# One stage in place of the first two of a decoder kernel: 4-bit round trip in natural order, context probabilities computed alongside

## The chip, the cores and the metric

One Trainium2 chip, all 8 NeuronCores, one launch. Each core owns half of one of the four sequences (128 of 256 tokens) and computes the early layers for the whole sequence. The metric is the device time of the slowest core in microseconds (us). Engines: PE is TensorE's matmul side and PEld its weight load, DVE is VectorE, ACT is ScalarE, POOL is GpSimd, SP is SyncE, which issues the DMAs.

## The reference, cut to what matters

The kernel computes two decoder layers of six steps each added to a residual. Only the first layer's three steps are touched, and one detail of the fifth step (attention over the context with rotary positions).

```python
x = x + attention(layernorm(x), w_qkv, b_qkv, w_out, b_out)     # 16 heads of 16
n = layernorm(x)                                                # the mixing step
query, key = ctx @ Wq.T + bq, ctx @ Wk.T + bk                   # of the context alone
x = x + n @ softmax(query @ key.T).T                            # mixes the 256 columns of n
w1, w2, w3 = (nf4_roundtrip(w) for w in (weight1, weight2, weight3))   # 704x256, 704x256, 256x704
n = layernorm(x)
x = x + (silu(n @ w1.T) * (n @ w2.T)) @ w3.T

def nf4_roundtrip(w):    # bf16
    # per block of 64 numbers: absmax; w/absmax goes to the nearest of 16 levels;
    # absmax minus the matrix's mean is itself rounded to 8 bits per group of 32 blocks;
    # result = level * restored scale
```

## The kernel before, in words

Every engine runs its own queue in program order, and semaphores tie the queues together. A stage ends with a barrier of all engines (`core.end_stage()`). Everything here is written out by hand: there is no scheduler; loops over "places" (`at` from FIRST to LAST) put the pieces in order.

**Stage 1, `stage_attention_0`** calls `small_head_attention` with `rope=False`. After layer norm (`norm`, turned to `normT`), q and k are projected, each is split into three bf16 parts (`high`, `remainder`, `middle`, `low`) that are transposed into `stacks`. For each of 16 heads PE makes scores (L401), DVE takes row maxima (L649), and these go through a transpose (L455), ACT and one DMA per 8 heads into the first row of the query stack. `shifted_scores` (L420) then multiply again with the shift inside, ACT takes the exponential (L548, `probT`), `values` (L438) sums four heads at a time, `turn_group` (L447) transposes, and `divide` (L656, L660) normalises into `norm`. At the end `turn(b, "att")` and `project(b, "out")` (L464, L473) and `add` (L730) give x1.

Between these pieces class `Nf4` does the 4-bit round trip of the three matrices. Each is loaded twice: once on 88 partitions (`raw`, one group of 32 blocks to a partition, for the maxima, L1035) and once turned (`turned`). Its 11 chunks of 352 or 512 columns each take: selection matmuls (L988) that spread the inverse absmax and the scale over rows, a multiply (L1101), an ACT copy (L1025), 15 threshold steps on DVE (L1073: one `tensor_scalar` that gives 0 or a level's difference), 15 matmuls with the identity that sum them in PSUM (L1004) and a multiply by the scale (`vector_back`, L1083). A DMA out (L913) and back in (L916) turns the scales of the third matrix.

**Stage 2, `stage_cross_ffn_0`**, after a barrier: projects the context (L1174), scores, softmax, transposes (L1193), normalises x1, mixes (L1205), adds (L1311), normalises again, and runs the feed-forward part: `upT` products (L1231, 48 matmuls with the high and the low part of the input), silu (L1276), product (L1338), high and low parts (L1280, L1343), then the down product (L1240, 24 matmuls) and the sum x3 (L1347). ACT widens the weights to fp32r (L1251). SP loads the third stage's weights (`MambaInputs.load`) here.

**Stage 4, `stage_cross_1`** calls the same `small_head_attention` with `rope=True`: 32 heads of 8, in 8 units of 4 heads. Score banks are PSUM 0, 1 and 5, `values(v)` handles two units (L438, 32 matmuls in the trace) at once, and their sums and their transposes share one bank that `divide` must have read.

## Time and profile before

| what | value |
|---|---|
| median of 3 runs | 415.2 us (414.25 to 416.03) |
| profiled execution, its own time | 414.7 us |
| its span (slowest core, core 1) | 412.9 us; the cores took 401.8 to 412.9 |
| PE busy | 317.7 us, 77% |
| DVE / ACT / POOL busy | 238.8 / 182.2 / 87.6 us |
| DMA | 34.34 MB, mean 83 GB/s |

The profiled execution lasts 1.8 us longer than its span. Stage 1 begins at 0 and its last instruction ends at 98.1; stage 2 runs from 99.2 to 133.2; stage 3 begins at 134.1. Stage 4 runs from 197.1 to 273.6. Busy shares are averages over stages; since the stages are separated by barriers, the time is the sum of the stages' lengths, and each has its own limit.

### The profile page before, as it was taken

How to read it: one execution, taken by the hardware profiler on the slowest of the kernel's cores; microseconds unless marked ns; L12 is line 12 of the kernel's file. 1: busy time of each engine (PE TensorE's matmuls, PEld its weight loads, DVE VectorE, ACT ScalarE, POOL GpSimd, SP SyncE). 2: the span in 40 equal slices, each digit the busy share in tenths (PEclk: the TensorE clock that was granted, in tenths of full speed). 3: DMA queues.
4: the chain of work that ended last, by engine and by line, in shares of the span. 5: the costliest groups of instructions: out<-in, count | busy, mean ns of one | idle time of the engine just before them, and what ended most of it. 6: DMA issues, size and time to landing. Idle time of an engine off the chain costs nothing. (4 is left out here: it accounts for less than half of the span.)

```text
span 412.9 us, 5671 instructions; the slowest of 8 cores (401.8 to 412.9 us)
## 1 busy us (share of the span) xinstructions
PE 317.7 (77%) x1960; PEld 236.7 (57%) x1960; DVE 238.8 (58%) x581; ACT 182.2 (44%) x367; POOL 87.6 (21%) x102
## 2 busy tenths in 40 slices
PE   1618799997566699597267897749689999769996
PEld 0407575634365587475144333337479999658885
DVE  3587998784333269534866850124777665287641
ACT  1134435503432397734343567301255655387541
POOL 1240000000000044700600000011357555113221
PEclk9967999999557599979555868776899999969999
DMA  6980000000830300000699300008300000089200
GB/s 152 201 203 9 2 0 3 2 0 7 256 131 1 89 0 2 1 2 0 194 295 353 134 2 2 0 4 364 134 1 2 2 0 2 1 268 385 111 2 13
DMA packets 14736, 34.34 MB, mean 83 GB/s; under 512 B 4250, under 2 KB 8138, under 8 KB 13588
## 3 DMA queue, kind: packets, MB, share of 16 engines
q1 hardware_dynamic: 14708, 33.98, 25.9%
q8 instruction: 16, 0.26, 0.3%
q14 instruction: 12, 0.10, 0.1%
HBM read 33.79 MB, written 0.16 MB: 82 GB/s over the span
## 5 line engine op out<-in xcount | busy, mean ns | idle before, releaser
L1004 PE MATMUL ps<-nf_steps,a_ident 128*128 128x352 bf16 (+1 forms) x165 | 33.9, 338 | 4.4 <-DVE ffn_up L1083 3.5
L98 POOL TENSOR_TENSOR row_rstd<-row_var,minus_half 128x2 f32<-128x2 f32 x6 | 4.2, 701 | 111.0 <-DVE row_var L88 111.0
L2103 ACT ACTIVATE a_prob<-ps,a_nmax 128x256 f32<-128x256 f32 x32 | 14.9, 470 | 23.8 <-DVE a_nmax L2169 23.8
L1004 PEld LDWEIGHTS ps<-nf_steps,a_ident 128*128 128x128 bf16 x165 | 15.2, 100 | 16.7 <-DVE ffn_up L1083 5.5
L649 DVE TENSOR_REDUCE x_nmax<-ps 128x2 bf16<-128x512 f32 x32 | 19.9, 684 | 7.4 <-PE ps L401 7.4
L1530 PE MATMUL ps<-m_ln_T,m_win 128*128 128x262 f32 x80 | 22.2, 428 | 0.0
L1073 DVE TENSOR_SCALAR nf_steps<-ffn_up 128x352 bf16<-128x352 bf16 x120 | 20.4, 243 | 0.0
L1781 DVE SCALAR_TENSOR_TENSOR m_acc<-ps,m_conv_w,m_acc 128x256 f32<-128x256 f32 x40 | 17.7, 478 | 4.6 <-ACT m_acc L1687 4.2
L548 ACT ACTIVATE x_probT<-ps 128x512 f32<-128x512 f32 x32 | 17.4, 595 | 6.0 <-PE ps L420 5.6
L2185 DVE TENSOR_TENSOR a_probT_low<-ps,a_probT_high 128x512 fp32r<-128x512 f32 x16 | 11.1, 692 | 15.4 <-ACT a_probT_high L2130 15.2
L1966 POOL TENSOR_TENSOR a_prob<-a_prob,a_inv 128x512 f32<-128x512 f32 x16 | 17.2, 1074 | 10.0 <-DVE a_inv L2176 10.0
L1530 PEld LDWEIGHTS ps<-m_ln_T,m_win 128*128 128x128 f32 x80 | 16.7, 216 | 2.9
L2001 PEld LDWEIGHTS ps<-a_hT,a_wq 128*128 128x128 f32 x128 | 16.4, 206 | 0.8 <-issue 0.5
L2001 PE MATMUL ps<-a_hT,a_wq 128*128 128x128 f32 x128 | 16.7, 288 | 0.0
L2320 POOL TENSOR_TENSOR e_gated<-e_gate,e_picked 128x512 f32<-128x512 f32 x8 | 10.0, 1246 | 30.3 <-ACT e_gate L2419 30.3
L2067 PE MATMUL ps<-a_wo,a_oT 128*128 128x256 f32 x64 | 16.3, 379 | 0.0
L1954 POOL CAST a_ident<-ident 128x128 bf16<-128x128 f32 x1 | 0.3, 291 | 68.4 <-POOLq L64 68.4
L2338 PE MATMUL ps<-e_weights_high,e_tT_high 128*128 128x512 f32 x32 | 14.6, 457 | 0.0
L2161 DVE TENSOR_TENSOR a_prod<-ps,a_wk_wv_rot 128x512 f32<-128x512 f32 x10 | 6.9, 689 | 12.3 <-PE ps L2001 6.6
L1482 POOL TENSOR_TENSOR m_conv<-m_acc 128x256 f32<-128x256 f32 x13 | 9.5, 728 | 20.9 <-DVE m_acc L1781 20.7
L420 PE MATMUL ps<-x_q_stacks,x_k_stacks 64*128 64x256 bf16 x64 | 11.3, 332 | 3.2 <-ACT x_probT L548 1.9
L1962 POOL TENSOR_TENSOR a_qT<-a_prod 128x512 f32<-128x512 f32 x8 | 10.7, 1340 | 11.9 <-DVE a_prod L2164 11.8
(390 smaller groups left out, 904.6 us busy)
## 6 DMA issues: line engine op xcount, KB each, us to landing
e_we<-in_experts SPq DMA_DIRECT2D x3, 1536.0 KB, 13.3
a_wq<-in_a_wq SPq DMA_DIRECT2D x8, 512.0 KB, 14.7
a_wo<-in_a_wo SPq DMA_DIRECT2D x8, 512.0 KB, 15.3
a_wq<-in_experts SPq DMA_DIRECT2D x2, 1536.0 KB, 10.2
a_wo<-in_experts SPq DMA_DIRECT2D x2, 1536.0 KB, 19.0
m_win<-in_m_winT SPq DMA_DIRECT2D x2, 1024.0 KB, 10.6
a_wk_wv_rot<-in_experts SPq DMA_DIRECT2D x1, 1536.0 KB
nf_pickU<-in_nf_pickU SPq DMA_DIRECT2D x1, 1152.0 KB
```

The lines of the kernel that those rows point to most:

```text
L420: mm = e.matmul(shifted_bank(n + i)[:, k * S:(k + 1) * S], stacks[1][r:r + PITCH, g, b * S + k * P:b * S + (k + 1) * P], stacks[0][r:r + P ...
L548: e.activation(probT[:, n % PT, :], shifted_bank(n), ACT.Exp).then_inc(s_ex, 1)
L649: e.tensor_reduce(nmax[:, c % 2, :, col], score_bank(n).rearrange("p (j k) -> p j k", j=2), AX.X, ALU.max, negate=True).then_inc(s_nm, 1)
L1004: e.matmul(ps[:, self.SUM_BANK, 0:w], self.ident16[:], self.steps[:, n % RING4, 0:w], start=(k == 0), stop=(k == self.LEVELS - 1), skip_gr ...
L1073: e.tensor_scalar(self.steps[:, n % RING4, 0:self.width(c)], self.scaled[m][:, bank, :], NF4_FROM[k], side[1], side[0], ALU.mult).then_inc ...
L1530: mm = e.matmul(bank_of(i)[kind], win[:, k, at:at + P], lnT[:, k], start=(k == 0), stop=(k == KD - 1))
L1781: ins = e.scalar_tensor_tensor(out, chan[:, :, HIST - back:WIDE - back], conv_w[:, c, TAPS - 1 - back:TAPS - back], part, ALU.mult, ALU.add)
L1966: e.tensor_tensor(prob[:, n % PR], prob[:, n % PR], inv[:, n % 2, :, None].to_broadcast([P, 2, S]), ALU.mult).then_inc(s_nrm, 1)
L2001: mm = e.matmul(bank_of(i)[:, j * P:(j + 1) * P], wq[:, k, h * P:(h + 1) * P], hT[:, k, OWN * P:T], start=(k == 0), stop=(k == KD - 1))
L2067: mm = e.matmul(ps[:, OUT, 0:D], oT[:, n % 2, j * P:(j + 1) * P], wo[:, 2 * n + j, :], start=(n == j == 0), stop=(n == NP - 1 and j == 1))
L2103: e.activation(prob[:, n % PR, j, :], heads(ps[:, SCORES[n % 2], :])[:, j, :], ACT.Exp, bias=nmax[:, n % 2, j:j + 1], accum_out=rsum[:, n ...
L2338: e.matmul(ps[:, bank, :], tH[:, k, :], of(wH, k), start=(k == 0), stop=False)
```

## The change

One function, `stage_layer_0`, replaces both stages and one barrier. The attention arithmetic is the same, head by head. What differs:

- **Natural order.** Each matrix is loaded once, as 128 partitions of 1408 numbers (22 blocks each). Absmax, inverse, scaling, steps and scale are applied in that layout, so there are no selection matmuls, no `turned` copies and no chunks: 3 matrices x 15 steps of 1408 columns, each summed by three matmuls of 512, 512 and 384 columns (`accumulate`), in PSUM banks 2, 3, 5.
- **Scales by DMA.** The 128x22 absmax values go to DRAM and come back as 88x32 groups; the restored scales go out and come back as 128x22 (four transfers on SP, in the middle of the stage).
- **Weights turned afterwards.** `levels` (ACT) copies the sums out of PSUM, `back` (DVE) multiplies, `turn_up` and `turn_down` transpose in PE, `copy_up` and `copy_down` put them into `upT` and `downT`.
- **The context's softmax** is computed between the steps.
- **The mix runs on raw x1.** Since the columns of the probabilities sum to one, n @ A = rstd * (x1 @ A - mean); so the transpose and the mix start from x1, and `centre` and `add_mixed` apply mean and rstd.
- The third stage's loads are issued in this stage, behind the stage's own.
- **Rotary stage:** two score banks instead of three, the third now holds the transposes; `values` runs unit by unit (16 in the trace) and waits for the copy of the sums instead of for `divide`.

```diff
-    S_BANKS, T_BANKS, AV_BANK, RING_BANK = (0, 1, 5) if rope else (0, 1), (2, 3), 4, 6
+    S_BANKS, T_BANKS, AV_BANK, TURN_BANK, RING_BANK = (0, 1), (2, 3), 4, 5 if rope else 4, 6
...
-            def values(v):
-                b = v * VU // UPB
+            def values(u):
+                v, g, b = u // VU, u % VU, u // UPB
...
-                if v >= 1:
-                    e.wait_ge(s_no, v)
+                if v >= 1 and g == 0:
+                    e.wait_ge(*((s_gc, v) if rope else (s_no, v)))
...
-        stage_attention_0(core, dram, cross)
-        core.end_stage()
         with ExitStack() as two_stages:
             mamba = MambaInputs(core, two_stages)
-            stage_cross_ffn_0(core, dram, cross, mamba)
+            stage_layer_0(core, dram, cross, mamba)
...
+            e.dma_start(core.x[:], d["x"]).then_inc(s_x, 16)
+            e.dma_start(core.ident[:], d["ident"]).then_inc(s_ident, 16)
+            e.dma_start(wq[:], d["a0_wq"]).then_inc(s_wq, 16)
+            e.dma_start(w4[:, 0, :], d["ffn_w"][0]).then_inc(s_w4[0], 16)
+            e.dma_start(wk[:], d["a0_wk"]).then_inc(s_wk, 16)
...
+            following.load(e, d)
...
+            rows(0)
+            e.wait_ge(s_s1, 3)
+            e.dma_start(d["nf4_absmax"].rearrange("(m p j) -> p m j", m=3, p=P), s1[:]).then_inc(s_s1out, 16)
+            e.wait_ge(s_s1out, 16)
+            e.dma_start(grouped[:], d["nf4_absmax"].rearrange("(m g n) -> g m n", m=3, g=NG)).then_inc(s_grouped, 16)
+            rows(1)
+            e.wait_ge(s_scale, 1)
...
+            def accumulate(n):
+                m, k = divmod(n, LEVELS)
+                if k == 0 and m:
+                    e.wait_ge(s_lev, len(CHUNKS) * m)
+                e.wait_ge(s_put, n + 1)
...
+            def step(n):
...
+                if n >= RING:
+                    e.wait_ge(s_acc, n - RING + 1)
+                side = (ALU.is_lt, -NF4_STEP[k]) if NF4[k + 1] <= 0 else (ALU.is_ge, NF4_STEP[k])
+                e.tensor_scalar(steps[:, n % RING, :], scaled[:, m], NF4_FROM[k], side[1], side[0], ALU.mult)\
+                    .then_inc(s_put, 1)
...
+            def back(m):
+                e.wait_ge(s_scl, 16)
+                e.wait_ge(s_lev, len(CHUNKS) * (m + 1))
+                e.tensor_tensor(blocks(w4[:, m]), blocks(scaled[:, m]), scl[:, m, :, None].to_broadcast([P, BLOCKS, NB]),
...
+            def up(f):
+                if f == 0:
+                    e.wait_ge(s_lev, 3 * len(CHUNKS))
+                    e.wait_ge(s_ex, NHA)
+                    e.wait_ge(s_xl, 1)
```

On DVE in the scores phase, before: names with `nf_` are those of the round trip, `a_nmax` are the maxima of two heads.

```order
L1083 TENSOR_TENSOR ffn_up<-ps,nf_spread 128x352
L1101 TENSOR_TENSOR ffn_up<-nf_up,ps 128x352
L1073 TENSOR_SCALAR nf_steps<-ffn_up 128x352 x7
L649 TENSOR_REDUCE a_nmax<-ps 128x2 x2
L1101 TENSOR_TENSOR ffn_up<-nf_up,ps 128x352
L1073 TENSOR_SCALAR nf_steps<-ffn_up 128x352 x8
L649 TENSOR_REDUCE a_nmax<-ps 128x2 x2
```

The same place of the changed kernel (heads 8 to 11; `l_x_inv` and `l_attn` are the context's softmax).

```order
L1455 TENSOR_REDUCE l_nmax<-ps 128x2
L1495 TENSOR_SCALAR l_steps<-l_scaled 128x1408
L1544 RECIPROCAL l_x_inv<-l_x_sum 128x2
L1546 TENSOR_TENSOR l_attn<-l_x_prob,l_x_inv 128x512
L1455 TENSOR_REDUCE l_nmax<-ps 128x2
L1495 TENSOR_SCALAR l_steps<-l_scaled 128x1408
L1455 TENSOR_REDUCE l_nmax<-ps 128x2
L1495 TENSOR_SCALAR l_steps<-l_scaled 128x1408
```

Two heads used to have 15 narrow steps and about three multiplies beside them; now each head has one wide step.

On PE where the exponentials are made, before: L420 is two heads of shifted scores, L438 the values of four heads, L447 their transposes, L1004 and L1001 sum the steps of a chunk.

```order
L438 MATMUL ps<-a_probT,a_v_b 32x256 x8
L1004 MATMUL ps<-nf_steps,a_ident 128x352 x8
L420 MATMUL ps<-a_q_stacks,a_k_stacks 128x256 x4
L447 MATMUL ps<-ident,a_attG 128x128 x2
L1004 MATMUL ps<-nf_steps,a_ident 128x352 x6
L1001 MATMUL ps<-nf_packT,nf_pickU 128x88 x4
L1004 MATMUL ps<-nf_steps,a_ident 128x352
L420 MATMUL ps<-a_q_stacks,a_k_stacks 128x256 x4
```

The same place now: L1030 is one head of shifted scores, L1062 one `accumulate`, L1044 the values, L1051 the transposes.

```order
L1030 MATMUL ps<-l_q_stacks,l_k_stacks 128x256 x2
L1044 MATMUL ps<-l_probT,l_v_b 32x256 x8
L1030 MATMUL ps<-l_q_stacks,l_k_stacks 128x256 x2
L1062 MATMUL ps<-l_steps,l_ident 128x512 x2
L1062 MATMUL ps<-l_steps,l_ident 128x384
L1030 MATMUL ps<-l_q_stacks,l_k_stacks 128x256 x2
L1051 MATMUL ps<-ident,l_attG 128x128 x2
```

The exponentials keep their place beside the sums of the steps, but with about three wide sums to four heads where there were 15 narrow ones.

On PE in stage 4, before (L401 scores of two heads, L420 shifted scores, L438 values of two units, L455 transposed maxima).

```order
L401 MATMUL ps<-x_k_stacks,x_q_stacks 128x256 x4
L420 MATMUL ps<-x_q_stacks,x_k_stacks 128x256 x4
L438 MATMUL ps<-x_probT,x_v_b 32x256 x16
L401 MATMUL ps<-x_k_stacks,x_q_stacks 128x256 x4
L420 MATMUL ps<-x_q_stacks,x_k_stacks 128x256 x4
L447 MATMUL ps<-ident,x_attG 128x128 x4
```

And now (L356, L375, L392, L402 are the same four pieces).

```order
L356 MATMUL ps<-x_k_stacks,x_q_stacks 128x256 x4
L375 MATMUL ps<-x_q_stacks,x_k_stacks 128x256 x4
L392 MATMUL ps<-x_probT,x_v_b 32x256 x8
L356 MATMUL ps<-x_k_stacks,x_q_stacks 128x256 x4
L375 MATMUL ps<-x_q_stacks,x_k_stacks 128x256 x4
L410 MATMUL ps<-x_ident,x_nmax 4x128 x2
```

Half as many value matmuls stand in one place, in twice as many places (one f32 matmul of the program is two in the trace, so x16 here is x32 there).

## Rows read from the trace of the kernel before

**Rows 1.** Busy time by stage: stretch, its length, each engine's busy us, PE clock, DMA share, GB/s.

```profile
0.00:98.10 98.10, 69.94 (x537) 46.64 (x537) 70.56 (x245) 32.12 (x52) 9.57 (x22) 0.93 0.26 60
99.20:134.10 34.90, 22.28 (x100) 18.09 (x100) 13.39 (x36) 12.27 (x23) 1.41 (x2) 0.64 0.39 116
```

**Rows 2.** Timeline of the start: start us, us, engine, what, idle before and releaser.

```profile
8.26 0.60 ACT L566 ACTIVATE a_ln_nT<-ps 128x512 f32<-128x512 f32 x1 [6.24 <-PE ps L464]
...
14.20 3.78 PE L473 MATMUL ps<-a_wq,a_ln_nT 128*128 128x256 f32 x8 [5.98 <-DMA a_wq<-in_w_qkvT]
...
18.08 0.69 DVE L688 SCALAR_TENSOR_TENSOR a_raw<-ps,a_bq 128x512 f32<-128x512 f32 x1 [4.18 <-PE ps L473]
```

**Rows 3.** DMA issues, first 60 us: count, KB each, us from issue to landing.

```profile
nf_raw<-in_ffn_w SPq DMA_DIRECT2D x3, 352.0 KB
a_wq<-in_w_qkvT SPq DMA_DIRECT2D x1, 256.0 KB, 11.0
```

**Rows 4.** Timeline, stage 1: first scores, first shifted scores, last values, output projection, x1.

```profile
37.45 0.60 PE L401 MATMUL ps<-a_k_stacks,a_q_stacks 112*128 112x256 bf16 x4
...
64.99 0.60 PE L420 MATMUL ps<-a_q_stacks,a_k_stacks 112*128 112x256 bf16 x4
...
85.40 1.07 PE L438 MATMUL ps<-a_probT,a_v_b 128*32 128x256 f32 x16
...
95.48 1.89 PE L473 MATMUL ps<-a_wo,a_ln_nT 128*128 128x256 f32 x8
97.40 0.69 DVE L730 TENSOR_TENSOR x<-x,ps 128x512 f32<-128x512 f32 x1 [1.03 <-PE ps L473]
```

**Rows 5.** Timeline, prices of the operations of stage 1.

```profile
8.61 2.28 DVE L1035 TENSOR_REDUCE nf_s<-nf_raw 88x32 f32<-88x2048 bf16 x1 [1.62 <-DMA nf_raw<-in_ffn_w]
74.62 1.36 DVE L1073 TENSOR_SCALAR nf_steps<-ffn_up 128x352 bf16<-128x352 bf16 x8
79.23 1.70 DVE L1073 TENSOR_SCALAR nf_steps<-ffn_down 128x512 bf16<-128x512 bf16 x8
81.42 1.90 PE L1004 MATMUL ps<-nf_steps,a_ident 128*128 128x512 bf16 x8
53.73 1.28 DVE L649 TENSOR_REDUCE a_nmax<-ps 128x2 bf16<-128x512 f32 x2
27.90 0.25 DVE L1059 TENSOR_TENSOR nf_scale<-nf_deq,nf_mean 88x96 bf16<-88x96 bf16 x1
```

**Rows 6.** Timeline, stage 2 and the start of stage 3.

```profile
107.53 3.75 PE L1205 MATMUL ps<-x_room,x_ln_nT 128*128 128x256 f32 x8 [0.87 <-DVE x_room L1307]
111.31 0.69 DVE L1311 TENSOR_TENSOR x<-x,ps 128x512 f32<-128x512 f32 x1 [3.94 <-PE ps L1205]
118.12 0.58 PE L1231 MATMUL ps<-f_x_high,f_upT 128*128 128x256 f32 x1 [2.14 <-DVE f_x_low L1330]
132.54 0.69 DVE L1347 TENSOR_TENSOR x<-x,ps 128x512 f32<-128x512 f32 x1 [5.20 <-PE ps L1240]
```

**Rows 7.** Timeline, SP: the scales go out to DRAM and come back.

```profile
28.44 0.30 SPq L913 DMA_DIRECT2D nf_scalers<-nf_pack  x1
32.14 0.39 SPq L916 DMA_DIRECT2D nf_rows<-nf_scalers  x1
nf_rows<-nf_scalers SPq DMA_DIRECT2D x1, 33.0 KB, 1.9
```

**Rows 8.** Timeline, stage 4: maxima, a block of values, the wait behind it.

```profile
229.08 7.26 DVE L649 TENSOR_REDUCE x_nmax<-ps 128x2 bf16<-128x512 f32 x12
240.62 3.64 PE L438 MATMUL ps<-x_probT,x_v_b 128*32 128x256 f32 x32
244.32 0.60 ACT L554 ACTIVATE x_attG<-ps 128x512 f32<-128x512 f32 x1 [2.72 <-PE ps L438]
```

**Rows 9.** Busy time by stretch, columns as in rows 1.

```profile
22.00:37.00 15.00, 6.04 (x50) 4.75 (x51) 11.32 (x36) 7.22 (x10) 4.74 (x9) 0.55 0.51 123
65.00:86.00 21.00, 20.79 (x187) 12.33 (x188) 15.99 (x82) 10.08 (x20) 0.00 (x0) 1.00 0.01 2
```

More of the change, by code:

```diff
@@ L1105 @@
+NHA = 16
+HDA = D // NHA
+PLACES = 6
+PITCH = (1 + PLACES) * HDA
+HV = 32
 class CrossInputs:
```

1255 lines of the change are left out of this document (751 added, 504 removed).

## The prediction

> **What bounds the kernel now.** I read the table of busy time by stage first [rows 1], because the stages are divided by barriers: a stage gives back exactly what it is shortened by, as long as nothing of the later ones was hidden in it. The two stages and the barrier between them take 133.2 us (to the end of the last sum, 132.54 + 0.69 in [rows 6]). In the first PE and DVE are each busy for about 70 of 98 us; in the second PE is busy for 22 of 35 and DVE for 13. So the first is limited by two engines in turn and the second by a chain in which one engine waits for the other. Then I read the timeline at its milestones. Stage 1 has four legs: normT is ready at 8.86 [rows 2]; the first scores start at 37.45, the first shifted scores at 64.99, the last values at 85.40, and x1 is there at 98.1 [rows 4]. In the first leg PE stands idle until 14.20 for the weights of q [rows 2], which landed 11.0 us after their issue, with three transfers of 352 KB ahead of them [rows 3]. In the third PE is busy for 20.8 of 21 us with the clock at its upper level [rows 9]: PE is the bound there. From the start of the last values 12.7 us pass, in which only the round trip's last chunks, the output projection and the sum run. Stage 2 is a chain: x2 at 112.0, the up products at 118.1, the sum at 133.2 [rows 6].
>
> **The prices.** A step on DVE takes 1.36/8 = 0.170 us for 352 columns and 1.70/8 = 0.213 for 512 [rows 5]. So a column costs 0.27 ns and a step 0.077 us besides, which makes 0.077 + 1408 x 0.00027 = 0.46 us for a wide one: 45 of them 20.5 us, against 120 x 0.170 + 45 x 0.213 = 30.0 before. On PE 512 columns take 1.90/8 = 0.23 us with the tail of the last, 0.215 without; a wide sum (1408 columns) is 0.60 at the upper level of the clock, twice that at the lower. An absmax is 2.28 x 1408/2048 = 1.6. A multiply of 1408 columns has no row of its length. From below it is bounded by a step (0.46), from above by one element per cycle: 96 bf16 columns by a broadcast took 0.25 [rows 5], and the 512-column sum from PSUM 0.69 [rows 6], that is 0.69 x 1408/512 = 1.9. I take 1.55, near the upper one, because the broadcast form of 96 columns is no quicker per column than that. There are six (three scalings, three times `back`), four of them on the path: from 4.4 us less to 1.4 us more. One maximum of a head is 0.64 [rows 5], a pair of matmuls for a head 0.3 (half of L420), the values of four heads 1.07 [rows 4].
>
> **The merged stage, leg by leg.**
> A. normT at 8.9, as before.
> B. The q weights now stand behind 320 KB instead of 1376 KB, so 11.0 us becomes less than the 7 us that are needed, and q starts at 8.9 instead of 14.2. DVE then has, up to the first maximum of a head: two absmax 3.2, two scalings 3.1, six steps 2.8, two inverses 1.0 (estimate from three short operations each), six operations of 0.69 for q, k and v (4.1), the context's bias and maximum 1.7, together 15.9, and it waits for ACT's two splits and for the value projection on PE at half clock, some 5 us. First maximum at 30, against 38.
> C. 16 maxima 10.2, 16 steps 7.4, the context's normalisation 0.8, the third absmax 1.6: 20.0 us on DVE. PE needs for the same stretch 16 heads x 0.3, 14 sums x 0.60 and their extra one for zero blocks, six stack transposes (1024 columns each, 0.43) and the transposed maxima, the context's scores and transposes: about 18, so DVE sets the pace, and first shifted scores at 50 against 64.99. This cover of 2 us is thin: at the lower clock PE would be the bound with 36.
> D. PE: 16 x 0.3 + 11 sums x 0.60 + four values x 1.07 + four transposes x 0.25 + small ones = 17 us, plus about 1.5 of semaphore latencies. Last values end at 68.5, against 86.5.
> E. `levels(1)` on ACT, the last group and `divide` come to 71, the transposes, their copy and the output projection (1.89 warm, [rows 4]) to 75. DVE comes to the sum by another way, which is the longer: `back` waits for the scales. They are computed at about 64 (DVE reaches them behind the group mean, which PE makes after the twelfth shifted head). Out to DRAM takes 3.7 us from issue to the next issue, and back 0.4 + 1.9 [rows 7], so they land at 70.5; two times `back` 3.1, three steps 1.4 and the sum 0.7 follow: 75.7. x1 at 76, against 98.1.
> F. The old stage 2 began with a barrier, statistics, normalisation, softmax and the turned probabilities: 13.9 us from x1 to x2 at 112.0. Now x1 is turned (0.7), two sums and six transposes stand ahead of the mix on PE (1.7), and the mix takes 1.9 at the upper clock (it took 3.75 at the lower, [rows 6]), then 0.9 on DVE. x2 at 81.5.
> G. From x2 to the input of the up products 6.1 us, as before [rows 6]; `levels(2)` comes behind `x_high` on ACT, 3 copies of 0.60 (the length of one in [rows 8]), where before only the subtraction of 0.7 on DVE followed: +1.1. Seven sums and ten transposes on PE fill the wait. 88.7.
> H. From there to the sum 15.1 as before, plus 22 narrow transposes on PE, 1.3. `back(2)` (1.55 on DVE) hides behind the first products and the silu; without that cover it would be paid in full. End at 105, against 133.2: **28 us less**.
>
> **A rule on the four small transfers.** The trace has one pair, with pieces of 384 bytes on the SBUF side: 3.7 us and 2.3 us [rows 7]. The new ones move pieces of 44 to 128 bytes, up to 384 of them. The row gives no size law, so 6.0 us a round trip is my value, between 4 (both as short as the one landing) and 9 (half as much again). The Trainium skill's page "DMA: Bandwidth & Descriptors", section "Specifications", says that line rate needs pieces of at least 512 bytes, with a read-modify-write below that; it speaks against this change, whose pieces are far below. If the smaller pieces cost by it what the upper bound has, the sum would be 3 us later, 391 where the row's own price gives 388.
>
> **Rotary stage.** With three score banks twelve maxima ran without a gap, 7.26 us [rows 8]. With two, the second head of a pair can't be written until the pair before has been read: a wait of about 0.5 us for each of 16 pairs where DVE is the bound (maxima 1.28 a pair), 0 where ACT is. Against it stands that a block of 32 value matmuls held PE for 3.64 us and let ACT wait 2.72 [rows 8]. There are four blocks, two or so at that price; half a block can mostly hide under the exponentials of two heads, and the last one is 1 to 1.8 us shorter. So +5 at most, -5 at most; I take +1.
>
> **The sum.** 28 less and 1 more on the profiled execution of 414.7 us, which is 0.5 under the median of 415.2. On the median: 388.2. I forecast **388 us**. About 0.5% (2 us) is what a measurement of this kernel can tell from no change.
>
> **The rivals.**
> - *Less waiting than I counted* (chance 0.17): B without the 5 us of waits, and values in halves gain 3 instead of losing the 1: 388 - 5 - 4 = 379. For it speaks that PE was busy almost throughout once it had started [rows 9]; against it that each leg of the old stages had waits that no price shows.
> - *PE at half clock where it is nearly the bound* (0.17). For: the lower level lasted from 22 to 37 while PE was busy for 6 of 15 us [rows 9], and the merged stage has such a stretch in B and in the tail. Against: once PE was busy it kept the upper level for 60 us [rows 9]. If half of leg C and a third of D run at the lower level: (9 + 6) us of PE work more, of which 2 hide: +13, 401.
> - *The scales arrive late* (0.08): all third-stage weights (about 4 MB) are in the queue ahead of the absmax and the maxima rows. If they are still moving at 45 us, the rows for shifted scores and then the scales slip by 5 to 8: 395.
> - *The change doesn't shorten stage 1* (0.03): the same pieces wait for each other in another order, and only the early q weights (5.3) and the barrier (1.1) are gained: 409.
> - *Slower than before* (0.02): the lower clock level over the whole merged stage. Its PE work is some 76 us at the upper level (48 wide sums 29, five projections and the mix 9.5, scores and shifted scores 9.6, stacks 4.6, values and groups 5.5, transposes 7, feed-forward 9 and the rest 2). It decides once more than 29 of these 76 us run at half rate with nothing to hide in; in full it is 388 + 38 = 426.
> - Mine: 0.53, and by itself 383 to 393.
>
> **How the numbers follow.** The range is 379 to 400: it leaves out the last two rivals (0.05), some four tenths each of the first and the second. Its lower end stands at the rival below, its upper just short of the one at half clock. It holds the bounds of the multiplies (-4.4, +1.4), of the transfers (-2, +3) and of the rotary stage (-6, +4). Faster by over 0.5%: all but the last rival and a little of the one before, 0.96; within 0.5% 0.02; slower 0.02.
>
> **What would show each step.** After: q's projection starting near 9; the first maximum of a head near 30 and maxima paced by about 1.1 us, each with its step behind it; the first shifted scores near 50, with PE busy for over nine tenths up to the last values near 68; `back` released by the scales' DMA near 70; x2 near 81; the first up product released by ACT's `levels` near 89; a wide step of 0.46 and a wide multiply of 1.55; stage 3 starting near 106. In the rotary stage gaps of about 0.5 us between pairs of maxima, value blocks of 1 to 1.8 us, and a length of 76.5 + 1. It is wrong if PE's clock is low between 30 and 70, if the multiply takes far from 1.55, if the stage's DMAs still run at 45, or if the rotary stage changes by more than 5.

## The result, and the profile after

The changed kernel takes 0.904 of the time before (95% interval 0.895 to 0.912): about 375 us against 414.7. The profiled execution took 376.69 us, its slowest core (core 3) 374.9, its other cores 369.3 to 374.1. I had forecast 388, range 379 to 400. The kernel is 13 us faster than forecast and 4 below the range. In many executions of the changed kernel and of its variants some cores ran at a lower mean granted clock (mostly 0.82 to 0.85, instead of 0.88 to 0.91) and the execution mostly took 380 us or more, so I leave these executions out where others remain, and otherwise compare single legs of cores at the upper value.

First the busy time by stage of the changed kernel (columns as in [rows 1]): merged stage, the three in the middle, the last.

```profile
0.00:97.61 97.61, 79.18 (x534) 52.58 (x534) 69.55 (x151) 44.32 (x79) 7.16 (x16) 0.96 0.26 77
98.90:160.73 61.83, 49.95 (x238) 39.91 (x238) 34.83 (x83) 36.49 (x85) 18.66 (x25) 0.85 0.07 16
161.70:235.07 73.37, 51.05 (x384) 25.66 (x384) 40.93 (x82) 35.00 (x57) 7.07 (x8) 0.72 0.45 138
236.00:322.90 86.90, 76.93 (x492) 66.83 (x492) 50.47 (x94) 37.45 (x110) 39.20 (x35) 0.90 0.19 60
324.00:374.90 50.90, 44.32 (x209) 37.15 (x209) 29.33 (x41) 28.96 (x40) 11.43 (x10) 0.93 0.47 158
```

The first row answers to the two of [rows 1]: their 133.2 us have become 97.6, with PE busy for 79 instead of 92 us and its clock at 0.96 instead of 0.93 and 0.64. Counted from last sum to last sum the slowest cores' spans, 412.9 and 374.9, divide so: merged stage 133.2 to 97.6 (-35.6), Mamba stage 63.0 to 63.1, rotary stage 77.4 to 74.3 (-3.0), attention 86.5 to 87.9, last stage 52.8 to 52.0.

The timeline of core 3 at the places that [rows 2, 4 and 6] show of before: q and k, first scores, first maximum, first shifted scores, last values, output projection, x1, mix, x2, up products, last sum (several answers, put in order of time).

```profile
8.50 3.53 PE L992 MATMUL ps<-l_wq,l_ln_nT 128*128 128x256 f32 x8 [0.78 <-ACT l_ln_nT L1280]
11.87 1.89 PE L992 MATMUL ps<-l_wk,l_ln_nT 128*128 128x256 f32 x8
...
26.65 0.38 PE L1012 MATMUL ps<-l_k_stacks,l_q_stacks 112*128 112x256 bf16 x2
...
27.46 0.69 DVE L1455 TENSOR_REDUCE l_nmax<-ps 128x2 bf16<-128x512 f32 x1
28.06 0.52 DVE L1495 TENSOR_SCALAR l_steps<-l_scaled 128x1408 bf16<-128x1408 bf16 x1
28.49 0.69 DVE L1455 TENSOR_REDUCE l_nmax<-ps 128x2 bf16<-128x512 f32 x1
...
46.12 0.38 PE L1030 MATMUL ps<-l_q_stacks,l_k_stacks 112*128 112x256 bf16 x2
46.34 0.76 PE L1062 MATMUL ps<-l_steps,l_ident 128*128 128x512 bf16 x3
46.94 0.38 PE L1030 MATMUL ps<-l_q_stacks,l_k_stacks 112*128 112x256 bf16 x2
...
61.10 1.07 PE L1044 MATMUL ps<-l_probT,l_v_b 128*32 128x256 f32 x16
66.34 1.89 PE L992 MATMUL ps<-l_wo,l_ln_nT 128*128 128x256 f32 x8
...
69.37 0.68 DVE L1470 TENSOR_TENSOR x<-x,ps 128x512 f32<-128x512 f32 x1
...
74.11 0.88 DVE L1560 SCALAR_TENSOR_TENSOR x<-ps,row_rstd,l_x_prob 128x256 f32<-128x256 f32 x2 [0.26 <-PE ps L1116]
...
81.72 0.39 PE L1132 MATMUL ps<-l_x_high,l_upT 128*128 128x256 f32 x1 [1.56 <-ACT l_scaled L1314]
...
96.92 0.69 DVE L1665 TENSOR_TENSOR x<-x,ps 128x512 f32<-128x512 f32 x1 [5.20 <-PE ps L1143]
```

A maximum and its step take turns on DVE without a gap, 1.03 us for the two. Every core keeps the same beat from the first maximum on: 18.7 us to the first shifted scores, 15.7 to the start of the very last value matmul, 5.1 from the start of x1's sum to that of the second half of x2's. What differs from core to core is when the first maximum comes (24.7 to 30.0), the way from the last value matmul to x1 (6.7 to 7.6), and the clock level near the end.

The 35.6 us lie along the whole way: 10.8 up to the first scores (37.45 to 26.65), 8.1 from there to the first shifted scores, 5.4 to the last block of values, 3.7 to x1 and 7.6 from x1 to the last sum.

| leg (ends at) | predicted | core 3 | leg predicted | leg measured |
|---|---|---|---|---|
| A normT, q starts | 8.9 | 8.5 | 8.9 | 8.5 |
| B first maximum | 30 | 27.5 | 21.1 | 19.0 |
| C first shifted scores | 50 | 46.1 | 20.0 | 18.7 |
| D last values end | 68.5 | 62.2 | 18.5 | 16.1 |
| E x1 | 76 | 70.1 | 7.5 | 7.9 |
| F x2 | 81.5 | 75.0 | 5.5 | 4.9 |
| G first up product | 88.7 | 81.7 | 7.2 | 6.7 |
| H last sum | 105 | 97.6 | 16.3 | 15.9 |

Busy time by leg on core 3: B, C, D and H.

```profile
8.40:27.50 19.10, 15.93 (x83) 11.95 (x84) 16.56 (x27) 7.93 (x7) 3.05 (x4) 0.91 0.92 297
27.50:45.00 17.50, 15.56 (x112) 9.06 (x111) 17.47 (x34) 8.36 (x14) 0.00 (x0) 1.00 0.04 10
45.00:62.20 17.20, 17.00 (x145) 8.94 (x143) 13.74 (x42) 11.30 (x23) 0.00 (x0) 1.00 0.03 4
...
81.70:97.60 15.90, 13.27 (x94) 11.52 (x94) 6.93 (x14) 5.78 (x16) 0.00 (x0) 0.87 0.00 0
```

DVE is busy for 16.6 of 19.1 us in leg B (it waits 2.5, I had said 5) and for all of C; PE for 17.0 of 17.2 in D. [Rows 9] had PE's clock at 0.55 from 22 to 37 us; that stretch is gone.

### The profile page after: what moved, and what is told of

It is laid out like the page before. It is cut to its first block and busy times, and to the rows that moved or that the text cites. A ratio compares the mean times of both kernels' runs of the same rounds, so it can differ in the third digit from the quotient of the medians.

```text
span 374.9 us, 5308 instructions; the slowest of 8 cores (369.3 to 374.9 us)
## 1 busy us (share of the span) xinstructions
PE 301.4 (80%) x1857; PEld 222.2 (59%) x1857; DVE 225.2 (60%) x451; ACT 182.3 (49%) x371; POOL 83.5 (22%) x94
## 5 line engine op out<-in xcount | busy, mean ns | idle before, releaser
L1062 PE MATMUL ps<-l_steps,l_ident 128*128 128x512 bf16 x135 | 33.5, 361 | 4.6 <-DVE l_steps L1495 2.9
L1495 DVE TENSOR_SCALAR l_steps<-l_scaled 128x1408 bf16<-128x1408 bf16 x45 | 22.7, 527 | 0.0
L1062 PEld LDWEIGHTS ps<-l_steps,l_ident 128*128 128x128 bf16 x135 | 12.4, 97 | 15.0 <-DVE l_steps L1495 3.7
L503 ACT ACTIVATE x_probT<-ps 128x512 f32<-128x512 f32 x32 | 17.4, 595 | 6.6 <-PE ps L375 6.3
L2500 DVE TENSOR_TENSOR a_probT_low<-ps,a_probT_high 128x512 fp32r<-128x512 f32 x16 | 11.1, 692 | 15.4 <-ACT a_probT_high L2445 15.2
L2281 POOL TENSOR_TENSOR a_prob<-a_prob,a_inv 128x512 f32<-128x512 f32 x16 | 17.2, 1074 | 10.0 <-DVE a_inv L2491 10.0
L1845 PEld LDWEIGHTS ps<-m_ln_T,m_win 128*128 128x128 f32 x80 | 16.5, 214 | 2.9
L356 PE MATMUL ps<-x_k_stacks,x_q_stacks 64*128 64x256 bf16 x64 | 12.7, 360 | 5.9 <-DVE x_nmax L604 4.1
L2316 PEld LDWEIGHTS ps<-a_hT,a_wq 128*128 128x128 f32 x128 | 16.1, 203 | 0.8 <-issue 0.5
L2316 PE MATMUL ps<-a_hT,a_wq 128*128 128x128 f32 x128 | 16.5, 286 | 0.0
L956 POOL TENSOR_TENSOR row_rstd<-row_var,minus_half 128x2 f32<-128x2 f32 x3 | 2.3, 774 | 60.1 <-DVE row_var L1416 60.1
## 6 DMA issues: line engine op xcount, KB each, us to landing
e_we<-in_experts SPq DMA_DIRECT2D x3, 1536.0 KB, 16.3
a_wq<-in_a_wq SPq DMA_DIRECT2D x8, 512.0 KB, 15.7
a_wo<-in_a_wo SPq DMA_DIRECT2D x8, 512.0 KB, 15.9
```

The costliest lines, as they stand in the source:

```text
L503: e.activation(probT[:, n % PT, :], shifted_bank(n), ACT.Exp).then_inc(s_ex, 1)
L1062: mm = e.matmul(out, ident16[:], steps[:, n % RING, a:z], start=(k == 0), stop=False, skip_group_check=True)
L1495: e.tensor_scalar(steps[:, n % RING, :], scaled[:, m], NF4_FROM[k], side[1], side[0], ALU.mult)\
L1845: mm = e.matmul(bank_of(i)[kind], win[:, k, at:at + P], lnT[:, k], start=(k == 0), stop=(k == KD - 1))
L2281: e.tensor_tensor(prob[:, n % PR], prob[:, n % PR], inv[:, n % 2, :, None].to_broadcast([P, 2, S]), ALU.mult).then_inc(s_nrm, 1)
L2316: mm = e.matmul(bank_of(i)[:, j * P:(j + 1) * P], wq[:, k, h * P:(h + 1) * P], hT[:, k, OWN * P:T], start=(k == 0), stop=(k == KD - 1))
```

## The experiments

The theory after the result: the mechanism is as predicted (DVE sets most of B, and C; PE sets D); the waits between the engines were priced too high, the clock in the stretches of low work too low, and the rotary edit gave something that I had not. Rivals: the early q weights or the mix on raw x1 carry more than their share; the scales' round trip sets x1; the 3 us of the rotary stage are an accident of the profiled core.

**1. The rotary edit alone.** On the kernel before, the whole edit of `small_head_attention`:

```
-    S_BANKS, T_BANKS, AV_BANK, RING_BANK = (0, 1, 5) if rope else (0, 1), (2, 3), 4, 6
+    S_BANKS, T_BANKS, AV_BANK, TURN_BANK, RING_BANK = (0, 1), (2, 3), 4, 5 if rope else 4, 6
...
-                if p == 1 and group_of(slot - LAG - 1) is not None:
-                    values(group_of(slot - LAG - 1))
+                if p == 1 and 0 <= slot - LAG - 1 < NU:
+                    values(slot - LAG - 1)
```

> The kernel before with the rotary edit alone: two score banks, values unit by unit, a bank of their own for the turned groups. The prediction gave this part +1 us; in the profiled cores the rotary stage went from 77.4 to 74.3 us. Theory 1 (a clock draw): in the trace before, the eight cores show two lengths of this stage, 73.9 (three cores) and 76.0 to 77.5 (five); after the change all eight show 74.1. At the same clock level the edit costs 0.2 us, and the cores here will again show two lengths: time within 1 us of before. Theory 2 (the edit itself brings it, by keeping PE busy in short pieces so that its clock stays up): all cores at 74.1 and the time 3 us below before.

Ratio to before 0.9923 (0.9889 to 0.9958): 3.2 us faster. The stage takes 74.1 us on all eight cores, where the kernel before shows 73.9 on three and 76.0 to 77.5 on five. Theory 2 holds: it is the edit.

**2. The changed kernel without it**, the same lines reversed.

> The changed kernel with the rotary stage as it was (three score banks, values in pairs of units). Theory 1: the same time as the changed kernel within 1 us, the stage 73.9 or 77.4 us by core. Theory 2: 3 us slower than the changed kernel, about 378 against 375.

0.9158 (0.9118 to 0.9198), two executions of 378.7 and 379.0 us: 5 us slower than the changed kernel's 0.9036, where theory 2 gave 3 and theory 1 none; the two intervals (0.9118 and 0.9123) just touch.

**3. and 4. Its two halves**, each on the kernel before. Banks alone (values stay in blocks of 32 matmuls; the bank of their own for the turned groups comes along, and with it the values' wait for the copy of the sums instead of for `divide`):

```
-    S_BANKS, T_BANKS, AV_BANK, RING_BANK = (0, 1, 5) if rope else (0, 1), (2, 3), 4, 6
+    S_BANKS, T_BANKS, AV_BANK, TURN_BANK, RING_BANK = (0, 1), (2, 3), 4, 5 if rope else 4, 6
```

> The kernel before with one half of the rotary edit: two score banks and a bank of their own for the turned groups, but values still in blocks of 32 matmuls. The whole edit alone made the stage 74.1 us on all eight cores, where before three had 73.9 and five 76.0 to 77.5. The prediction said that this half costs up to 5 (gaps between pairs of maxima). If it costs nothing and the other half brings all, the cores show 74 and 77 again and the time is within 1 us of before. If the free bank is what helps (values don't wait for the divisions), the cores show 74 alone.

Units alone (three score banks stay, and the values wait for the divisions):

```
+    S_BANKS, T_BANKS, AV_BANK, TURN_BANK, RING_BANK = (0, 1, 5) if rope else (0, 1), (2, 3), 4, 4, 6
...
+                    e.wait_ge(s_no, v)
```

> The kernel before with the other half: values unit by unit (16 matmuls at a time), three score banks as before, the turned groups in the values' bank, so that the next values wait for the divisions. If short blocks of values are what keeps the second stretch at the lower clock away (PE at 0.50 for 6 us, busy for 5.8, from 60 us into the stage, on the cores with 77), all cores show about 74 and the time is 3 below before.

Two banks alone: 1.0034 (1.0004 to 1.0063), the stage 77.9 to 80.2 us. Units alone: **0.9801** (0.9751 to 0.9852), 8.3 us faster than before, where I had expected 3, the stage 69.6 to 71.1. The halves pull against each other. Busy time in 6 us pieces of the rotary stage: the kernel before on core 1 (stage from 196.2), two banks alone on core 0 (stage from 192.1), units alone on core 0 (stage from 194.6), the same phases of each.

```profile
220.20:226.20 6.00, 5.27 (x38) 2.47 (x38) 4.97 (x8) 1.43 (x3) 0.00 (x0) 0.50 1.02 364
...
256.20:262.20 6.00, 5.82 (x45) 2.42 (x47) 0.00 (x0) 2.68 (x5) 0.00 (x0) 0.50 0.01 3
```

```profile
216.10:222.10 6.00, 4.53 (x27) 1.59 (x24) 4.02 (x7) 1.40 (x2) 0.00 (x0) 0.50 1.02 331
...
252.10:258.10 6.00, 4.10 (x40) 1.98 (x44) 0.61 (x3) 4.36 (x9) 0.00 (x0) 0.94 0.01 3
258.10:264.10 6.00, 4.68 (x53) 2.36 (x48) 0.61 (x3) 2.70 (x5) 0.00 (x0) 0.77 0.00 0
```

```profile
218.60:224.60 6.00, 5.26 (x38) 2.41 (x36) 4.97 (x8) 1.49 (x3) 0.00 (x0) 0.50 1.00 334
...
254.60:260.60 6.00, 4.42 (x48) 2.14 (x47) 0.93 (x5) 3.25 (x6) 0.00 (x0) 1.00 0.01 3
```

From 24 to 30 us into the stage DVE, which sets the pace there, is busy for 4.97 of 6 us with three banks and 4.02 with two. The gap between pairs of maxima that I had named is in the changed kernel's timeline (core 3), at the price that I had given it:

```profile
188.86 1.29 DVE L604 TENSOR_REDUCE x_nmax<-ps 128x2 bf16<-128x512 f32 x2 [0.49 <-PE ps L356]
```

From 60 us on, the kernel before has PE at 0.50 and busy for 5.82 of 6 us on this core; with units the clock stays at 1.00. That second stretch is on the five cores of the kernel before that take 76.0 to 77.5 and on none of the three that take 73.9, and yet units bring all eight to 69.6 to 71.1. The rest lies earlier. From 44 to 48 us into the stage PE is still at 0.50 on every core of the kernel before, and of the whole edit too, and already at 0.79 to 0.90 on every core with units alone (core 0 of each):

```profile
234.20:238.20 4.00, 4.00 (x36) 1.64 (x38) 1.29 (x2) 1.90 (x5) 0.00 (x0) 0.50 0.02 5
```

```profile
238.60:242.60 4.00, 3.79 (x42) 1.53 (x38) 2.67 (x5) 2.89 (x6) 0.00 (x0) 0.87 0.02 4
```

So units give 3 to 4 us where there was no second stretch, and about as much again where there was one. That the clock is the cause of both, and not only their companion, is argued from these rows; no run changes the clock here and leaves the rest.

**5. The clock in the old stage 2.** The kernel before, with matmuls that nothing reads in PE's waits:

```
+            def fill(n):
+                bits = core.ident[:].bitcast(BF16)
+                for _ in range(n):
+                    e.matmul(ps[:, 5, 0:2 * P], bits[:, 0:P], bits, start=True, stop=True)
...
+                    fill(4)
                     mix(b - 2)
...
+            fill(18)
             norm1.tensor(e)
+            fill(12)
             e.wait_ge(s_xl, 1)
```

> The kernel before with 46 extra matmuls of 256 bf16 columns in stage 2, into a PSUM bank that nothing reads, placed in PE's waits (8 before the turned probabilities, 4 before the mix, 18 behind it, 12 before the up products, 4 behind the context's projections). They ask what share of the gain of the merged stage is TensorE's clock and not overlap: before, the mix (3.7 us against 1.89 after the change) and the first half of the up products ran at a granted clock of 0.5. Theory 1 (clock a part of it): the clock goes to 1.0 by the mix, the mix takes 1.9, the up products 0.28 each from the start, stage 2 is 3 to 4 us shorter, the time 3 to 4 below before. Theory 2 (the clock doesn't answer to such work, or the waits set the stage): within 1 us of before, or slower by up to 2 where the extra matmuls run past a wait.

0.9912 (0.9883 to 0.9941): 3.7 us faster, and stage 2 takes 28.7 us on seven cores and 29.6 on one, where it took 33.3 to 35.1: some 5 us less (the next stage gives 1 of them back, 62.8 us at the median over the cores against 61.6). The timeline of PE on core 1, the mix and the first up products:

```profile
109.77 1.99 PE L1211 MATMUL ps<-x_room,x_ln_nT 128*128 128x256 f32 x8 [0.35 <-DVE x_room L1318]
111.60 2.13 PE L1176 MATMUL ps<-ident 128*128 128x256 bf16 x18
...
118.09 0.39 PE L1242 MATMUL ps<-f_x_high,f_upT 128*128 128x256 f32 x1 [0.83 <-DVE f_x_low L1341]
118.31 0.28 PE L1242 MATMUL ps<-f_x_low,f_upT 128*128 128x256 f32 x1
```

The mix takes 1.99 instead of 3.75 us [rows 6], and each of the first up products 0.28 instead of 0.41 (before, the last 29 of the 48 took 0.27 to 0.30 as well). Theory 1, and more of it than I had expected. So some 5 of the merged stage's 35.6 us (3.7 of the kernel's time) could have been had without merging anything.

**6. Late q weights.**

```
+            for m in range(3):     # the three transfers of the 4-bit weights first
+                e.dma_start(w4[:, m, :], d["ffn_w"][m]).then_inc(s_w4[m], 16)
             e.dma_start(wq[:], d["a0_wq"]).then_inc(s_wq, 16)
```

> The changed kernel with the three transfers of the 4-bit weights ahead of q's again, as the kernel before had them. It prices leg B's first claim, that the early q weights are worth 5.3 us. Theory 1: q's projection starts 4 to 6 us later and everything behind it moves with it: x1 at about 75 on the core that shows 70 now, the time 4 to 5 above the changed kernel's 375. Theory 2 (vector engine sets leg B): the absmax and scalings are done while q is awaited, and less than 2 us are lost.

The median is 390.1 us, and I read this one by its legs. q starts at 10.4 to 11.9 us, median 11.15, against 8.2 to 9.1. The first maximum comes at 27.3 to 29.0, median 27.8, against a median of 25.3 over the 24 cores of the next three experiments, profiled beside it: 2.5 us late, all of q's delay. (The changed kernel's first profile has a median of 27.4 with q early. Its cores differ by how long DVE waits between q's start and the first maximum, 1.0 to 5.7 us, and the difference of 2.5 is small beside that.) The PE row on core 4:

```profile
11.30 3.46 PE L992 MATMUL ps<-l_wq,l_ln_nT 128*128 128x256 f32 x8 [3.79 <-DMA l_wq<-in_a_wq]
```

So the delay is passed on, but it is 2.5 us and not 5.3, even with the same 1056 KB ahead: q's weights land 7.3 to 8.8 us after their issue on the eight cores, and in the kernel before they took 9.3 to 11.0. The rest of the 5.3 goes with the kernel that the same bytes are loaded in: what stands ahead lands on 88 partitions there and on 128 here. No run takes the layout alone.

**7. and 8. Which engine sets C and D.** Thin sums on PE, then thin steps on DVE:

```
-                for i, (a, z) in enumerate(CHUNKS):
+                for i, (a, z) in enumerate(CHUNKS if k in (0, LEVELS - 1) else CHUNKS[:1]):
```

> Leaves out most of PE's sums: of the 15 steps of each matrix only the first and the last are added over 1408 columns, the others over 512 (the weights come out wrong). PE loses 0.39 us for each. If leg C (first maximum to first shifted scores, 18.6 us) is bound by DVE, it stays within 0.5; if PE's thin cover counts, it shortens. Leg D (45 to 62, PE busy for 17.0 of 17.2 us) has 11 sums, nine or so of them thin, and shortens by about 3, down to what ACT (11.3 busy) and DVE (13.7 busy) leave.

```
-                e.tensor_scalar(steps[:, n % RING, :], scaled[:, m], NF4_FROM[k], side[1], side[0], ALU.mult)\
+                width = ROW if n < RING else BANK
+                e.tensor_scalar(steps[:, n % RING, 0:width], scaled[:, m, 0:width], NF4_FROM[k], side[1], side[0], ALU.mult)\
```

> Leaves out most of DVE's steps: from the ninth on they compute 512 of 1408 columns (the weights come out wrong); PE still adds 1408. DVE loses about 0.24 us for each. If leg C is bound by DVE (17.5 busy of 17.5), its 14 or so thin steps give 3.4 us less than 18.6, of which PE (15.6 busy of 17.5) lets only about 2 be seen: 16.5. Leg D stays within 0.5 because PE sets it.

Busy time of core 0: the changed kernel in C and D, thin sums in C, thin steps in C.

```profile
27.40:46.00 18.60, 16.66 (x116) 9.44 (x115) 18.57 (x36) 8.36 (x14) 0.00 (x0) 1.00 0.32 98
46.00:62.80 16.80, 16.11 (x141) 8.68 (x141) 13.22 (x40) 12.00 (x24) 0.00 (x0) 1.00 0.05 7
```

```profile
24.80:43.50 18.70, 11.92 (x81) 6.12 (x82) 18.66 (x36) 7.76 (x14) 0.00 (x0) 1.00 0.40 128
```

```profile
25.30:42.70 17.40, 15.69 (x115) 9.62 (x116) 16.06 (x37) 8.33 (x14) 0.00 (x0) 1.00 0.43 132
```

C keeps its 18.7 us on every core when PE has over a quarter less to do, and falls to 17.4 when DVE has 2.5 less: DVE sets it, and something else stands only 1.2 us behind (DVE is then busy for 16.1 of 17.4 us, PE for 15.7; which of the waits between them it is was not separated). D, here to the start of the very last value matmul, keeps 15.6 with thin steps and falls from 15.7 to 14.1 on five cores and 14.5 to 15.2 on three with thin sums, though these take 18 or more of its 30 sum matmuls from PE, some 3.5 us (an estimate from the 0.60 of a wide sum); the core with 15.2 had a granted clock of 0.89 in it. So PE sets D, and what stands behind is 0.5 to 1.6 us away. I had expected 2.1 less in C and 3 in D; both legs are nearer to balance than their busy times say.

**9. The scales' way back.** They are multiplied by ones that are there from the start; the second transfer is gone.

```
+            e.memset(scl[:], 1.0).then_inc(s_scl, 1)
...
-                e.wait_ge(s_scl, 16)
+                e.wait_ge(s_scl, 1)
```

> Leaves out the way back of the scales from DRAM: the weights are multiplied by ones that are there from the start. The prediction priced the round trip 6.0 us and let it set x1, as the longer path; in the trace back(0) was released by the scales at 64.99, and the output projection ended at 68.2, 1.1 before the sum. If the scales set x1, it comes 1.1 us earlier and no more, because the output projection is then the last; if DVE's own queue sets it, nothing moves.

From the start of the very last value matmul to x1's sum: 6.7 to 6.8 us on all cores, against 6.7 to 7.6 in the changed kernel. The wait costs 0 to 0.8 us, by core. In the changed kernel the transfers and `back` on core 3 (timeline of SP, and of DVE), and the same `back` on core 6 without the trip:

```profile
59.67 0.29 SPq L947 DMA_DIRECT2D nf_scales<-l_scales  x1
61.27 0.39 SPq L949 DMA_DIRECT2D l_scales<-nf_scales  x1
...
64.99 3.16 DVE L1501 TENSOR_TENSOR l_w<-l_scaled,l_scales 128x1408 bf16<-128x1408 bf16 x2 [0.73 <-DMA l_scales<-nf_scales]
```

```profile
62.47 3.15 DVE L1501 TENSOR_TENSOR l_w<-l_scaled,l_scales 128x1408 bf16<-128x1408 bf16 x2
65.53 1.39 DVE L1495 TENSOR_SCALAR l_steps<-l_scaled 128x1408 bf16<-128x1408 bf16 x3
66.84 0.68 DVE L1470 TENSOR_TENSOR x<-x,ps 128x512 f32<-128x512 f32 x1
```

Without the wait the sum still stands behind two `back` and three steps without a gap: DVE's own queue sets x1.

**10. The mix on the normalised x1**, as before:

```
-            turn("x1", core.x, (s_add, 1))
+            turn("x1", norm, (s_cen, NT))
...
-            centre()
+            normalise(1, s_cen)
```

> The changed kernel with the mix on the normalised x1, as the kernel before had it: x1's turn now waits for statistics (1.0 us from the sum to the variance), POOL's root (0.9) and two normalisations (0.6), behind which DVE's queue holds two steps. From x1 to x2 the changed kernel takes 5.1 us on every core; I expect 2.3 to 2.9 more there. If the sums and the queue of steps had hidden that chain anyway, less than 1.

0.9162 (0.9091 to 0.9234), so 5.2 us slower than the changed kernel's ratio. From x1 to x2 9.8 to 11.4 us, against 5.1: 5 to 6 more, twice what I had expected. PE and DVE on core 0:

```profile
71.46 1.08 PE L985 MATMUL ps<-ident,l_ln_n 128*128 128x128 f32 x4 [4.17 <-DVE l_ln_n L1421]
...
73.75 0.53 DVE L1495 TENSOR_SCALAR l_steps<-l_scaled 128x1408 bf16<-128x1408 bf16 x1 [2.44 <-PE ps L1062]
...
75.33 2.98 PE L1116 MATMUL ps<-l_attnT,l_xT 128*128 128x256 f32 x8
```

PE waits for the normalised x1 with all its sums queued behind, DVE's next step then waits for those sums, and on this core the clock falls in the wait: the mix takes 2.98 us, against 1.89. The queues keep the order that was made for the mix on raw x1, so this is what the edit is worth as it stands, not what the best order with the old mix would lose.

**11. Extra matmuls in the rotary stage** of the changed kernel, 65 of them (the expectation says 77, a miscount), up to 40 us into the stage, into the bank of the turned groups.

```
+            FILLS = {-9: 20, -5: 12, -4: 4, -3: 4, -1: 4, 1: 1, ...} if rope else {}
             for at in range(FIRST, LAST):
+                fill(FILLS.get(at, 0))
```

> The changed kernel with 77 extra matmuls of 256 bf16 columns in PE's waits of the rotary stage's first 40 us, into the bank of the turned groups, which nothing uses until later. In the changed kernel PE's granted clock is 0.5 from 162 to 209 us there, though PE is busy for 3 to 4.8 of each 5 us from 180 on. If filling the waits brings the upper level, the q projection takes 1.9 instead of 3.75, and the stretch from 200 to 210, where PE is busy for 8.9 of 10 us at the lower level, shortens by 3 to 4: the time 4 to 6 below the changed kernel's 375. If the level is held down there by something else (the DMA share is 0.7 to 1.06 in the first 38 us of that stage), the extra work costs up to 2 us.

0.9323 (0.9297 to 0.9350), with cores at 0.84 to 0.87 in every execution, so the ratio doesn't say whether the kernel itself became slower. On the cores at the upper value (4 to 7) the stage takes 73.6 to 74.2 us, against 74.1: the clock rose early (0.92 instead of 0.50 from 6 to 12 us into the stage on core 7) and at most 0.5 us came of it. That DVE and the transfers set that part would explain it; it was not tested. (The expectation's 0.5 from 162 to 209 us is too plain: the mean there is 0.57 on core 3.)

**12. The same in the tail** of the merged stage and ahead of the next one:

```
+                    fill(8, GATE[0])
                     e.wait_ge(s_lev, 3 * len(CHUNKS))
...
+                fill(10, DOWN)
                 e.wait_ge(s_up[2], 2)
...
             def turn():
+                fill(20, 6)
                 e.wait_ge(s_n, NT)
```

> The changed kernel with 38 extra matmuls of 256 bf16 columns in PE's waits: 8 before the up products, 10 before the down products, 20 before the first transposes of the next stage. On half of the cores x2 to x3 takes 22.4 us instead of 21.1, with the granted clock at 0.5 in the second half of the down products, and the next stage 63.1 instead of 61.9. If filling keeps the upper level, all cores show 21.1 (or 0.3 more) and 61.9: the slowest core 1.5 to 2.5 shorter. If the waits set these legs, no change.

x1 to x3 takes 26.2 us on all eight cores, where the changed kernel shows 26.2 on five and 27.6 on three: this part works. The next stage takes 59.7 and 60.7 us on the two cores that kept the upper value in it, against 61.9 to 63.2. The ratio is 0.9001 (0.8977 to 0.9025) beside 0.9079 (0.9037 to 0.9121) for the changed kernel run next to it. The kernel before took 424 to 428 us beside these, so they compare with each other and not with the 0.9036 above.

> The changed kernel again, unchanged, beside the next three. About 375 us, ratio 0.904 to before.

The legs of its cores repeat those of the first profile: 26.2 or 27.6 to 27.7 us from x1 to x3, rotary stage 74.0 to 74.1.

**13. Towards a faster kernel.** Three score banks and values by unit, on the changed kernel:

> The changed kernel with three score banks in the rotary stage again, values still unit by unit, turned groups back in the values' bank. On the kernel before this combination made the stage 69.6 to 71.0 us, the whole edit 74.1: the stage 70, the time 4 below the changed kernel's, about 371.

> The changed kernel with three score banks, values unit by unit: on the cores that ran undisturbed in the last call the rotary stage took 69.5 to 69.7 us against 74.1, so about 370.5, ratio 0.893.

I had expected 371 and 370.5 us, and the best executions took 381.9 and 377.2. In the rotary stage six cores of the first run and all eight of the second reach a clock of 1.00: they take 69.5 to 74.4 us, eight of the fourteen at most 71.1, where the changed kernel takes 74.0 to 74.4 on every core of its three profiles. So the 4 us that units alone had given on all eight cores come here on some. The longest is core 1 of the second run, where the clock rises late again; from 44 to 48 us into the stage, core 1 and then core 4, which takes 70.0:

```profile
201.50:205.50 4.00, 4.00 (x31) 1.19 (x31) 2.01 (x4) 2.41 (x5) 0.00 (x0) 0.50 0.02 5
```

```profile
200.10:204.10 4.00, 3.73 (x41) 1.62 (x38) 3.25 (x6) 3.41 (x7) 0.00 (x0) 0.83 0.00 1
```

The ratio is 0.9002 (0.8920 to 0.9083) in the first, beside 0.9079 for the changed kernel, and 0.9310 (0.9224 to 0.9395) in the second, against a kernel before of 412 to 416 us; there the medians are 384.8 against 389.1 for the changed kernel (`after_third`, below). With the tail's extra matmuls and the next stage's:

> Both of these edits on the changed kernel: if they are independent, 4 and about 2 us below it, 369. If the fuller PE brings a lower clock elsewhere, no better than the three banks alone.

0.8839 (0.8699 to 0.8979), median 382.0 us against 388.9 for the changed kernel beside it. And last, without those of the next stage, and with the sum of x1 one step earlier in DVE's queue:

```
             step(39)
+            add()
             step(40)
-            add()
```

> units_again with 18 extra matmuls in the tail of the merged stage (8 before the up products, 10 before the down products) and the sum of x1 ahead of step 40 in DVE's queue. The output projection ended 0.45 us before the sum started on every core, behind three steps: x1 comes 0.4 earlier. From x2 to x3 all cores show 21.1, none 22.4. About 1.5 below units_again: 369.

> The changed kernel, unchanged, as the measure for the next two on the same chip: about 375 us, ratio 0.904.

From the start of the very last value matmul to that of x1's sum it takes 6.5 to 7.0 us, against 6.7 to 7.6 in the changed kernel, the medians 0.5 apart: the 0.4 that the earlier sum was to bring. x1 to x3 is 26.3 on all cores, 0.1 more than the changed kernel's shorter value. Median 383.5 against 389.1 for the changed kernel on this chip (0.986); its best execution took 370.5 us, with cores of 361.7 to 368.7, where the changed kernel's best of all was 373.0 with 368.7 to 371.2. By these two it is the fastest version here by 0.7 to 1.4%, and the runs don't say it closer.

## Why the prediction missed, step by step

The forecast counted 27 us from the profiled execution; it gave 38. The 11 are 7.4 in the merged stage, 4.0 in the rotary stage, and 0.6 the other way in the rest.

**A and the early q weights.** q started at 8.5, as predicted, 5.7 us earlier than in [rows 2]. That all of it comes from the new order was wrong: late_q, with the old order, starts q 2.5 us late and not 5.3.

**B, mis-sized by 2.1.** The operations were counted right (15.9 us against 16.6 busy), "some 5 us" of waiting for ACT's splits and the value projection at half clock were not: DVE waited 2.5 on this core, and none of it for the splits. k's projection already ran at the upper level (1.89 us), the granted clock of the leg was 0.91, and only q's projection was slow by it (3.53), and the value projection, behind a wait of PE (3.23 us; DVE waited 0.97 for it). The 5 us are what the worst core shows: on core 2 DVE waited 5.7 (2.8 of them for q's bias, which POOL scales first, and 1.7 for the value projection) and the leg took 21.6, while on core 5 it waited 1.0 and the leg took 16.4. In a second profile of the same kernel core 3 has 16.41 us of work in 16.48: there DVE sets the leg without a wait.

**C, mis-sized by 1.3.** DVE sets it (experiments 7 and 8). A maximum costs 0.60 and a wide step 0.43 us when the next follows; I had taken 0.64 and 0.46: over 16 of each that is 1.1 of the 1.3 us. The wide multiply, which no row had priced, took 1.6 (two in 3.16 us, experiment 9) for the 1.55 that I took.

**D, mis-sized by 2.4, the largest term of this stage.** PE sets it (busy for 17.0 of 17.2 us, and thin sums shorten it), so the mechanism held. A wide sum costs the predicted 0.60 (46.34 to 46.94), but a head's pair of shifted scores 0.22 to the next start (46.12 to 46.34) and not 0.3, which is 1.3 us over 16 heads, and the "about 1.5 of semaphore latencies" hardly showed in a leg in which PE is busy for 17.0 of 17.2 us.

**E, right in time (7.9 for 7.5) and mostly wrong in its cause.** I had the scales land at 70.5, 2.0 us behind the last values, and let `back` wait for them. (The forecast's own terms, 64 and 6.0, give 70.0.) On core 3 they were issued at 59.67, 2.5 us before the last values end and not 4.5, and `back` began at 64.99, 2.8 behind, released by them as I had said. The two transfers took 5.3 us (I had priced 6.0). But the wait was only 0.7, because steps and `divide` kept DVE busy until 64.26, and without the trip the leg keeps all but 0 to 0.8 us (experiment 9): DVE's queue sets x1. The agreement of the two times is luck. The Trainium skill's "DMA: Bandwidth & Descriptors", section "Specifications", speaks against pieces this small; here the second transfer, of 16.5 KB in pieces of 44 bytes at its landing, took 3.7 us from issue to use, so nothing beyond the price from [rows 7] shows.

**F, G, H right within 0.6 each.** (F's own terms add to 5.2; the forecast had 5.5.) The mix at 1.89 us and x2 at 5 us behind x1 came as said; experiment 10 shows that the mix on raw x1, in this order of the queues, carries 5 to 6 us of it. `levels(2)` released the first up product, and `back(2)` hid.

**The rotary stage, the wrong sign: +1 said, -3.0 measured.** This is the step that failed by its working, and not by a price alone. Both prices were in the text (up to 5 for two banks, up to 5 for short blocks of values), and I set them against each other by a guess. Measured apart, the banks cost 0.34% of the time alone (1.4 us) and 3 to 4.5 us of the stage beside unit-wise values (74.1 us against 69.6 to 71.1), and the values give 8.3. What I had missed is that a block of 32 value matmuls at the lower clock (3.64 us, [rows 8]) isn't only slow itself: on the cores that set the time it came with a second stretch at 0.50 from 60 us on, which is on none of the eight cores of rot_only or of rot_units. The gaps of 0.5 us between the pairs came as said (0.49), and their cost was within my bound; the gain of the values was beyond it. How the two share the measured -3.0 is read from the runs of the halves, and why the clock rises earlier with short blocks stays open.

**The rivals.** "Less waiting than I counted" is the one that came nearest. Its second half, values that gain 3 instead of losing 1, is what was measured (-3.0); of its first, B without the 5 us, half came on core 3. It gave 379; C and D go beyond it, and I had given it 0.17. The half clock did not come in C and D (1.00 in both), where it would have cost. Late transfers were not the matter either: they were over when C began on core 3 (DMA share 0.04), and on core 0, where the share in C was still 0.32, the leg took the same 18.7 us.

What no run separates is the natural order itself. That it shortens the way to the last values is worked out from the counts and prices of the steps and sums, which the legs C and D bear out; a kernel with the merged stage and the old layout was not built.

## What to carry to other kernels

When two chains are merged, price the merged stretch by the engine that sets it, at the rate of back-to-back rows, and add waits only where an engine has nothing else queued: in a merged stage the other chain's work is what fills them. Ask of every stage with a low granted clock what it would take at the upper one, before a gain is put down to overlap: here 46 idle matmuls gave 5 us of a 34 us stage and 3.7 of the whole. And where an edit has two halves of opposite sign, measure them apart; the better half alone was worth 8.3 us and the pair 3.2.

## What the runs showed of the hardware

- The granted clock fell behind PE's own waits, and the length of the wait ahead of x1's turn alone did not tell where. In experiment 10 that wait was 4.17 us on core 0 and 3.52 on core 4, and the mix took 2.98 on both; it was 3.97 on core 3 and 3.51 on core 1, and the mix took 1.89. In stage 2 filler work took the clock to 1.00 from the mix to the up products on all eight cores; in the rotary stage it raised it too, and the stage hardly changed.
- The q weights behind 1056 KB of other transfers landed 9.3 to 11.0 us after their issue in the kernel that lays those out on 88 partitions, and 7.3 to 8.8 in the one with 128.
- A DRAM round trip of 16.5 KB out of and back to SBUF took 5.3 us (1.6 from issue to issue, 3.7 to the use), with the queues otherwise quiet; [rows 7] has 3.7 for the first part, with other transfers under way.
- On DVE the next operation starts before the row of the last one ends: a wide step of 0.52 us is followed after 0.43, a maximum of 0.69 after 0.60.
